# Stores and loads issued in pairs, and a reordered start and end, in a gated convolution on one core

### What is the reference?

```python
def _L0_conv_ref(x, w1, b1, wk, bk, b_adap, w_fuse, b_fuse):
    f = relu(_conv1x1(x, w1, b1))                     # 128 -> 32 channels
    pooled = x.reshape(N, C, 3, H // 3, 3, W // 3).max(axis=(3, 5))
    g = relu(_conv1x1(pooled, w1, b1))                # 9 gates per image and channel
    W_dyn = wk[...] * g[:, :, None, :, :] + bk[...]   # a 3x3 kernel for each image
    y = conv3x3(f, W_dyn, groups=N) + b_adap
    return _conv1x1(y, w_fuse, b_fuse)                # 32 -> 128 channels

x = x + _L0_conv_ref(group_norm(x, 32 groups), ...)   # x: 32 x 128 x 96 x 96, float32
```

### What does the change do?

From half 16 on, SP gives the two stores of an image and then the two loads for their slots, where it gave a store and a load by turns. At the start, the first image's four partial sums are reduced by VectorE (one, of both parts of the first half) and ScalarE (two), not by VectorE (two) and ScalarE (one). GpSimd folds the two partial sums of half 3 into one of half the length, which VectorE then reduces. The second image's gates get a place of their own in PSUM and are taken after the first half's third addition, and VectorE's strip maxima move by a place there. For the last image, its statistics are summed and taken one group later and GpSimd folds its weights ahead of the sum.

```diff
--- before.py
+++ after.py
@@ -56,6 +56,7 @@
 SUMPIX = HPIX // 4
 AHEAD = 3
 EARLY = 4
+PAIRED = 16
 
 
 REFS = 3
@@ -117,6 +118,7 @@
         c_ps = ctx.enter_context(nc.psum_tensor("c_ps", [P, 4, BANK], f32))
 
         gate_ps = c_ps[:, 3, 400:400 + TAPS + 1]
+        first_gate_ps = ab_ps[:, 3, 400:400 + TAPS + 1]
         stat_ps = c_ps[:, 3, 416:424]
         ref_ps = c_ps[:, 3, 440:440 + N]
         zb_ps = c_ps[:, 3, 432:433]
@@ -197,6 +199,10 @@
                     eng.wait_ge(x_loaded_low[h % SLOTS], 16 if h < SLOTS else 32)
 
 
+        def gate_of(n):
+            return first_gate_ps if n == 1 else gate_ps
+
+
         def stats_of(m):
             return stats[:, 2 if m == 0 else m % 2, :]
 
@@ -261,12 +267,18 @@
             with nc.allow_non_contiguous_dma(reason="the first pixel of each image"):
                 sp.dma_start(pixels[:], x_d.rearrange("n p w -> p n w")[:, :, 0]).then_inc(pixels_loaded, 16)
 
+
             for h in range(STEPS - GROUPED):
                 store(h)
                 if h == 0:
                     load(SLOTS)
-                elif 1 < h and h - 1 + SLOTS < STEPS:
+                elif 1 < h < PAIRED:
                     load(h - 1 + SLOTS)
+                elif h == PAIRED + 1:
+                    load(h - 2 + SLOTS)
+                if h > PAIRED and h % HALVES == 1 and h + SLOTS < STEPS:
+                    load(h - 1 + SLOTS)
+                    load(h + SLOTS)
             for h in range(STEPS - GROUPED, STEPS):
                 for g in range(GROUPS):
                     store_group(h, g)
@@ -283,15 +295,19 @@
                 here(pool, h, 2 * CROWS * j, 2 * CROWS * (j + 1))
                 if h == 2 and j == 0:
                     pool.wait_ge(first_by_dve, 1)
-                if h == 3 and j == 0:
-                    pool.wait_ge(first_by_act, 1)
-                if h == 3 and j == 1:
-                    pool.wait_ge(first_by_dve, 2)
+                if h == 3:
+                    pool.wait_ge(first_by_act, 1 + j)
                 nc.gpsimd.tensor_tensor(sums[h % 2][:, j * SUMPIX:(j + 1) * SUMPIX], quarter(h, 2 * j),
                                         quarter(h, 2 * j + 1), ALU.add).then_inc(summed, 1)
 
+
+            def fold_pair():
+                pool.wait_ge(summed, 2 * EARLY)
+                nc.gpsimd.tensor_tensor(sums[1][:, 0:SUMPIX], sums[1][:, 0:SUMPIX], sums[1][:, SUMPIX:2 * SUMPIX],
+                                        ALU.add).then_inc(summed, 1)
+
             def sums_before(h):
-                return 2 * min(h, EARLY) + 3 * max(h - EARLY, 0)
+                return 2 * EARLY + 1 + 3 * (h - EARLY)
 
             def sum_quarter(h, j):
                 if j == 1:
@@ -343,12 +359,16 @@
             for h in range(HALVES, EARLY):
                 pair(h, 0)
                 pair(h, 1)
+            fold_pair()
             for t in range(1, STEPS):
                 n, k = t // HALVES, t % HALVES
                 ahead = t + AHEAD < STEPS
+                last = t + AHEAD >= STEPS - 2
+                if last and k == 1 and n + 1 < N:
+                    fold_weights(n + 1)
                 if ahead:
                     sum_quarter(t + AHEAD, 1)
-                if k == 1 and n + 1 < N:
+                if not last and k == 1:
                     fold_weights(n + 1)
                 if ahead:
                     sum_quarter(t + AHEAD, 2)
@@ -371,14 +391,16 @@
                                      bias=ref[:, m:m + 1], scale=-1.0,
                                      accum_out=stats_of(m)[:, 4 + p:5 + p]).then_inc(squared, 1)
 
-            def first_total():
-                act.wait_ge(summed, 3)
-                part = sums[1][:, 0:SUMPIX]
-                nc.scalar.activation(part, part, ACT.Copy, accum_out=stats_of(0)[:, 1:2]).then_inc(first_by_act, 1)
+
+            def first_total(j):
+                act.wait_ge(summed, 3 + j)
+                part = sums[1][:, j * SUMPIX:(j + 1) * SUMPIX]
+                nc.scalar.activation(part, part, ACT.Copy, accum_out=stats_of(0)[:, 1 + j:2 + j]
+                                     ).then_inc(first_by_act, 1)
 
             def total(h):
                 wait(act, totalled, h - HALVES)
-                act.wait_ge(summed, 2 * EARLY + 3 * (h + 1 - EARLY))
+                act.wait_ge(summed, 2 * EARLY + 1 + 3 * (h + 1 - EARLY))
                 part = sums[h % 2][:, 0:SUMPIX]
                 nc.scalar.activation(part, part, ACT.Copy,
                                      accum_out=stats_of(h // HALVES)[:, h % HALVES:h % HALVES + 1]
@@ -413,7 +435,8 @@
             for h in range(HALVES):
                 square(h, 0)
                 square(h, 1)
-            first_total()
+            first_total(0)
+            first_total(1)
             square(2, 0)
             square(2, 1)
             act.wait_ge(f_zeroed, 1)
@@ -454,15 +477,14 @@
                 dve.wait_ge(zb_ready, 1)
 
 
-            def first_total(k):
-                part = sums[0][:] if k == 0 else sums[1][:, SUMPIX:2 * SUMPIX]
-                dve.wait_ge(summed, 2 if k == 0 else 4)
-                nc.vector.tensor_reduce(stats_of(0)[:, 2 * k:2 * k + 1], part, AX.X, ALU.add
-                                        ).then_inc(first_by_dve, 1)
+            def first_total():
+                dve.wait_ge(summed, 2)
+                nc.vector.tensor_reduce(stats_of(0)[:, 0:1], sums[0][:], AX.X, ALU.add).then_inc(first_by_dve, 1)
 
             def second_total(k):
-                dve.wait_ge(summed, 2 * (HALVES + k + 1))
-                nc.vector.tensor_reduce(stats_of(1)[:, k:k + 1], sums[k][:], AX.X, ALU.add).then_inc(totalled, 1)
+                dve.wait_ge(summed, 6 if k == 0 else 2 * EARLY + 1)
+                part = sums[0][:] if k == 0 else sums[1][:, 0:SUMPIX]
+                nc.vector.tensor_reduce(stats_of(1)[:, k:k + 1], part, AX.X, ALU.add).then_inc(totalled, 1)
 
             def strip_maximum(h, j):
                 m, p = h // HALVES, 3 * (h % HALVES) + j
@@ -492,10 +514,10 @@
 
             def take_gates(n):
                 dve.wait_ge(gates_summed, n + 1)
-                nc.vector.scalar_tensor_tensor(fbias[:], gate_ps[:, TAPS:TAPS + 1], -1.0, b1, ALU.mult,
+                nc.vector.scalar_tensor_tensor(fbias[:], gate_of(n)[:, TAPS:TAPS + 1], -1.0, b1, ALU.mult,
                                                ALU.add).then_inc(fbias_ready, 1)
                 dve.wait_ge(fbias_ready, n + 1)
-                g = gate_ps[0:CM, 0:TAPS].rearrange("p (q k) -> p q k", q=1).to_broadcast([CM, CHUNKS, TAPS])
+                g = gate_of(n)[0:CM, 0:TAPS].rearrange("p (q k) -> p q k", q=1).to_broadcast([CM, CHUNKS, TAPS])
                 at = tapsel[:, :].rearrange("p (q k) -> p q k", q=CHUNKS)[:, :, 0:TAPS]
                 nc.vector.tensor_scalar(at, g, fbias[0:CM, :], 0.0, ALU.add, ALU.max
                                         ).then_inc(tapsel_ready, 1)
@@ -511,24 +533,35 @@
                 part = group(h, g)
                 nc.vector.scalar_tensor_tensor(part, c_banks(h, g)[:, :, 0:GPIX], zbias[:], part, ALU.add,
                                                ALU.add).then_inc(c_added, 1)
+
+
+
+            def strips_due(t, g):
+                late = 1 if t == 1 else 0
+                return max(3 * EARLY, min(3 * (t + AHEAD) + g - late, 3 * STEPS))
+
+            def strips(t, g):
+                before = strips_due(t, g - 1) if g > 1 else strips_due(t - 1, 3)
+                for s in range(before, strips_due(t, g)):
+                    strip_maximum(s // 3, s % 3)
+                    if s % STRIPS == STRIPS - 1:
+                        pool_maxima(s // STRIPS)
 
             take_ref(0)
             for h in range(HALVES):
                 for j in range(3):
                     strip_maximum(h, j)
             pool_maxima(0)
-            first_total(0)
-            first_total(1)
+            first_total()
             take_zbias()
+            take_ref(1)
             take_stats(0)
-            take_ref(1)
             strip_maximum(2, 0)
             take_gates(0)
             strip_maximum(2, 1)
             strip_maximum(2, 2)
             for t in range(STEPS + 1):
                 n, k = t // HALVES, t % HALVES
-                ahead = t + AHEAD < STEPS
                 if t == 0:
                     for j in range(3):
                         strip_maximum(3, j)
@@ -539,29 +572,26 @@
                     pool_maxima(1)
                     continue
                 product(t - 1, 0)
-                if k == 1 and 1 < n + 1 < N:
+                if k == 1 and 1 < n + 1 < N - 1:
                     take_stats(n + 1)
                 add(t - 1, 0)
-                if ahead:
-                    strip_maximum(t + AHEAD, 0)
+                strips(t, 1)
                 product(t - 1, 1)
-                if t == 1:
-                    take_stats(1)
+                if k == 1 and n + 1 in (1, N - 1):
+                    take_stats(n + 1)
                 add(t - 1, 1)
```

(38 more changed lines are left out.)

### Where does the old version spend its time?

One profiled execution on the slowest core, in us unless ns is written; L12 is line 12 of the kernel. 1 busy time (PEld: TensorE's weight loads), 2 busy tenths in 40 slices (PEclk: granted clock), 3 DMA queues, 4 the chain that ended last, 5 costly groups with the idle time before them and its releaser, 6 DMA issues.

```text
span 740.8 us, 14308 instructions
## 1 busy us (share of the span) xinstructions
PE 628.8 (85%) x5738; PEld 257.2 (35%) x5738; DVE 687.9 (93%) x555; ACT 571.2 (77%) x708; POOL 572.5 (77%) x420
## 2 busy tenths in 40 slices
PE   1889989999998889888888888889888888889794
PEld 0333333333333333333333333333333333333341
DVE  6899999999999999989999999999999999999965
ACT  6778898888878877778878788778788777789730
POOL 6779888889788889787789777788777797797710
PEclk9999999999999999999999999999999999999998
DMA  9998999999999999999999999999999999999878
GB/s 359 423 358 324 398 414 432 427 430 429 426 432 430 429 429 428 431 428 431 429 431 427 426 424 428 424 427 421 431 422 423 427 417 394 425 425 417 345 274 293
DMA packets 31058, 303.53 MB, mean 410 GB/s; under 512 B 6736, under 2 KB 13200, under 8 KB 14096
## 3 DMA queue, kind: packets, MB, share of 16 engines
q1 hardware_dynamic: 30848, 302.48, 97.8%
q10 hardware_dynamic: 144, 0.13, 0.1%
HBM read 151.60 MB, written 150.99 MB: 408 GB/s over the span
## 4 chain that ended last, share of the span: by engine, by line
DMA 36%; DVE 35%; POOL 11%; PE 8%; issue 8%; ACT 1%; SPq 0%; DVEq 0%; POOLq 0%; ACTq 0%
DVE x_sb L512 19%; DMA x_out<-x_sb 18%; DMA x_sb<-x_in 17%; DVE strip_max L473 13%; POOL sums L304 10%; PE c_ps L625 3%; PE ab_ps L612 1%; PE ab_ps L601 1%; PE ab_ps L584 1%; DVE stats L465 1%; PE c_ps L645 1%; DVE tapw L505 1%; DVE stats L460 1%; DVE tapsel L500 0%; PE ab_ps L592 0%
## 5 line engine op out<-in xcount | busy, mean ns | idle before, releaser
L512 DVE SCALAR_TENSOR_TENSOR x_sb<-c_ps,zbias,x_sb 128x1536 f32<-128x1536 f32 x190 | 342.1, 1801 | 6.7 <-PE c_ps L625 6.7
L473 DVE TENSOR_REDUCE strip_max<-x_sb 128x3 f32<-128x1536 f32 x192 | 332.5, 1735 | 0.2 <-DMA x_sb<-x_in 0.2
L304 POOL TENSOR_TENSOR sums<-sums,x_sb 128x1152 f32<-128x1152 f32 x120 | 317.5, 2646 | 12.9
L370 ACT ACTIVATE squares<-x_sb,ref 128x2304 bf16<-128x2304 f32 x128 | 282.8, 2209 | 37.8 <-DMA x_sb<-x_in 33.4
L304 POOL TENSOR_TENSOR sums<-x_sb 128x1152 f32<-128x1152 f32 x60 | 159.8, 2663 | 78.3 <-DMA x_sb<-x_in 75.2
L625 PE MATMUL c_ps<-fields,tapw 32*128 32x384 f32 x1520 | 181.3, 531 | 12.9 <-DVE x_sb L512 12.2
L584 PE MATMUL ab_ps<-x_sb,w_fold 128*32 128x480 f32 (+2 forms) x1536 | 157.6, 536 | 25.1 <-ACT fields L409 24.4
L392 ACT ACTIVATE f_sb<-ab_ps,fbias 128x480 f32<-128x480 f32 (+1 forms) x192 | 115.8, 632 | 57.4 <-PE ab_ps L584 54.2
L612 PE MATMUL ab_ps<-s_sb,const_sb 32*128 32x384 f32 x1152 | 137.9, 488 | 9.9 <-ACT s_sb L399 9.9
L601 PE MATMUL ab_ps<-f_sb,stw 128*32 128x392 f32 x1152 | 139.4, 497 | 6.6 <-ACT f_sb L392 6.6
L612 PEld LDWEIGHTS ab_ps<-s_sb,const_sb 32*128 32x128 f32 x1152 | 71.6, 184 | 69.1 <-ACT s_sb L399 32.9
(11 more groups left out here) (50 smaller groups left out, 230.8 us busy)
## 6 DMA issues: line engine op xcount, KB each, us to landing
x_out<-x_sb SPq DMA_DIRECT2D x60, 2304.0 KB, 19.0
x_sb<-x_in SPq DMA_DIRECT2D x52, 2304.0 KB, 16.7
x_sb<-x_in SPq DMA_DIRECT2D x20, 1152.0 KB, 16.9
x_out<-x_sb SPq DMA_DIRECT2D x12, 768.0 KB, 4.9
x_sb<-x_in SPq DMA_DIRECT2D x6, 768.0 KB, 8.4
const_sb<-const_in SPq DMA_DIRECT2D x1, 352.5 KB, 10.5
const_sb<-const_in ACTq DMA_DIRECT2D x1, 128.0 KB, 5.1
w_sb<-w_in SPq DMA_DIRECT2D x1, 64.0 KB, 10.6
```

What stands on the lines that cost most here:

```text
L304: nc.gpsimd.tensor_tensor(to, quarter(h, 0) if j == 1 else to, quarter(h, j), ALU.add).then_inc(summed, 1)
L370: nc.scalar.activation(squares[:], half(h)[:, j * QPIX:(j + 1) * QPIX], ACT.Square, bias=ref[:, m:m + 1], scale=-1.0, accum_out=stats_of(m ...
L473: nc.vector.tensor_reduce(strip_max[:, p, :], blocks, AX.XY, ALU.max).then_inc(maxed, 1)
L512: nc.vector.scalar_tensor_tensor(part, c_banks(h, g)[:, :, 0:GPIX], zbias[:], part, ALU.add, ALU.add).then_inc(c_added, 1)
```

### How long did it take before?

| what | value |
|---|---|
| time, median of 3 runs | 744.78 us (743.81 to 745.48) |
| profiled execution, its own time | 742.58 us |
| its span | 740.8 us |
| VectorE (DVE) busy | 687.9 us, 93% |
| TensorE (PE) busy | 628.8 us, 85% |
| GpSimd (POOL) busy | 572.5 us, 77% |
| ScalarE (ACT) busy | 571.2 us, 77% |
| moved by DMA | 303.53 MB, mean 410 GB/s |
| chain that ended last | DMA 36%, DVE 35%, POOL 11%, PE 8%, issue 8% |
| wait of SP for a store ahead of a load | 339.9 us in 50 waits |

### What happened to the run time?

Change in run time: +0.84%.

The changed kernel took 750.52 us (median of 6 runs, 747.61 to 752.02) against 744.99 us of the kernel before (6 runs, 743.81 to 745.53): a ratio of 1.0084, with a 95% interval of 1.0066 to 1.0102. It is slower by 5.5 us. The forecast was 738.0 us.

What follows compares the result with a forecast made beforehand. The prediction took the DMA engines to bound most of the run, with VectorE and TensorE setting the end. Sum: 744.8 - 5.6 (earlier load) - 1.2 (start), moved weight fold nothing, = 738.0 us; range 733.0 to 742.8.

Steps and rivals of the forecast that it cites:

- Over most of the run the DMA engines set the pace: Middle of the run, 160 to 400 us: DMA engines bound it, share 1.01 at 429 GB/s; one half costs 11.22 us.
- Pairing changes no byte, so I expect no other rate in the middle: Middle of the run: pairs of stores and loads change only the order of transfers, so the DMA rate stays the same.
- The queue should not run dry, since at each issue one whole transfer is still in it: DMA queue at each issue in the paired stretch: one whole transfer still queued, so no idle time was expected.
- The prediction's own way to a slower kernel: SP's wait for a pair's second store empties the queue (3.3 us), earlier landing lost: 746.9 us; chance of slower 0.09.
- The load that the chain passes through, that of an image's second half, lands one transfer earlier, minus 5.6 us: Load of an image's second half: goes out ahead of one store it stood behind before, saving 5.6 us.
- So the whole tail should move by that transfer, once: After the last loads, where VectorE and TensorE set the end: everything comes 5.6 us earlier, once, not per image.
- The start gains 1.2 us: Start: part of the first totals leaves VectorE and the second image's gates come later, so first stores come sooner; minus 1.2 us.

### Why was the prediction wrong?

The kernel became slower, 750.5 against 745.0 us, where 738.0 us was forecast. The main cause: with the two stores of an image and then its two loads given in pairs, each load is given with one transfer ahead of it in the queue, where it had two with stores and loads by turns, and the packets of a pair's second load then take longer. The transfers alone, without any computing, took 728.7 us in pairs and 719.2 us by turns, and 720.9 us in pairs whose loads were given some five transfers ahead. With the pairs alone changed, the kernel took 751.8 us against 743.4; with all but the pairs changed, 742.2 us. So runs of the whole kernel show that the pairs are the cause; that it is the number of transfers ahead was run with the transfers alone, and for the whole kernel it is argued from there.

Step by step:

- **"Over most of the run the DMA engines set the pace": right.** The changed kernel with one load put back in its old turn gave VectorE 6.2 us more in one stretch, and its ratio to the kernel before stayed at 1.0084.
- **"Pairing changes no byte, so I expect no other rate in the middle": wrong, and the step that failed.** In 160 to 400 us the rate was 429 GB/s before and 415 after, while the DMA engines were busy all the time (a share of 1.01 and of 1.00). From the first landing of a pair of loads to the second it took 6.20 us, against 5.5 for a transfer at full rate. The kernel before lost time between its transfers too, so the difference is smaller than 0.7 us a pair: an image's four transfers took 22.54 us before and 22.81 after, and 21.86 by turns and 22.42 in pairs with the transfers alone.
- **"The queue should not run dry, since at each issue one whole transfer is still in it": right as it stands, and no protection.** The DMA share stayed at 1.00. But one transfer ahead was too little for a load behind a load. The prediction's own way to a slower kernel, 746.9 us, had SP held up and the queue empty for 0.15 us in each pair, and the earlier landing lost. What the trace shows is no idle time but slow packets at full share, 0.51 us per engine around a pair's second load.
- **The load that the chain passes through, that of an image's second half, lands one transfer earlier, minus 5.6 us: the order moved, and nothing was gained.** Counted by place in the list, the 113th whole transfer (60 loads and 53 stores) landed at 648.4 us before and at 655.6 after, 7.1 us later. The load of the second half of image 29 (of images 0 to 31) was the 113th before and is the 112th after; it landed at 650.0 us against 648.4, only 1.6 later, so against its queue it did come 5.5 us earlier. But the image's first half landed at 643.9 against 637.2, and GpSimd sums both. The two halves now land 6.1 us apart where they were 11.2 apart, and GpSimd needs 8.2 us for one. The prediction followed the chain through the second half's load and did not ask what would be last once that came sooner.

GpSimd in time, before and then after (columns: start us, busy us, engine, line, operation, tiles, count, and the idle time before with what ended it):

```profile
648.51 2.65 POOL L304 TENSOR_TENSOR sums<-x_sb 128x1152 f32<-128x1152 f32 x1 [0.28 <-DMA x_sb<-x_in]
651.31 5.42 POOL L304 TENSOR_TENSOR sums<-sums,x_sb 128x1152 f32<-128x1152 f32 x2
```

```profile
644.00 2.68 POOL L320 TENSOR_TENSOR sums<-x_sb 128x1152 f32<-128x1152 f32 x1 [2.93 <-DMA x_sb<-x_in]
...
649.49 5.45 POOL L320 TENSOR_TENSOR sums<-sums,x_sb 128x1152 f32<-128x1152 f32 x2
654.89 2.68 POOL L320 TENSOR_TENSOR sums<-x_sb 128x1152 f32<-128x1152 f32 x1
657.71 5.43 POOL L320 TENSOR_TENSOR sums<-sums,x_sb 128x1152 f32<-128x1152 f32 x2
```

Before, the last half's sum starts as soon as its load has landed. After, it starts at 654.89, 4.9 us after its load, and with no wait for a DMA: GpSimd is still at the first half. The sums begin 6.4 us later (654.89 less 648.51), and the span is 6.6 us longer. The chain of waits after the change says the same, with six sums in a row behind the load that lands at 643.94:

```profile
616.84 16.21 DMA x_out<-x_sb
633.07 10.87 DMA x_sb<-x_in
644.00 2.68 POOL sums L320
...
652.28 5.29 POOL sums L320 x2
657.71 2.64 POOL sums L320
660.50 2.66 POOL sums L320
...
665.00 0.90 PE c_ps L655 x8
```

So the account has two parts. The queue was 7.1 us late by that point, and of the 5.5 us that the earlier place brought, 4.8 were lost behind GpSimd (4.9 us of delay, where it was 0.1): 7.1 - 5.5 + 4.8 = 6.4. Of the 7.1 us, 1.1 were there before the first pair (the 38th transfer landed at 228.9 us against 227.8). The kernel with the pairs alone changed was as late there, 228.8 us, with the start of the kernel before, so this part is not laid to the change. The rest came up while the pairs ran, with 394 slow packets against 138. By the same figures, with a queue on time the earlier landing would have brought some 0.7 us and not 5.6; this is an estimate from the two traces, and no run tried it.

- **"So the whole tail should move by that transfer, once": right in kind, the tail moved with the last loads.** From the third addition of half 57 to that of half 63 it took 56.2 us before (678.9 to 735.1) and 56.1 after (685.3 to 741.4).
- **The start gains 1.2 us: not shown.** In the profiled executions the third addition of half 0 ended at 47.7 us against 50.7, but that of half 2 at 72.3 against 72.4. TensorE's granted clock was 0.94 in 45 to 60 us where it was 1.00 before, so part of the stretch ran at 1.2 GHz. The start and end changed alone gave a ratio of 0.9994 (0.9969 to 1.0020), so 1.2 us is neither shown nor excluded.

The undisturbed stretches ran at 429 to 432 GB/s. The Trainium skill, "DMA: Bandwidth & Descriptors", section "Where 436 GB/s comes from", puts the fabric's ceiling at 435 GB/s and says that for transfers between HBM and SBUF a limit of some 358 GB/s binds, which is half of what the two cores of an HBM stack have. The trace agrees with the first figure, and on this one core the second did not bind: with the transfers alone, 432 GB/s were moved between HBM and SBUF for 200 us on end.

### What carries over to other kernels?

When a queue is saturated, what order its transfers have can still change its rate: look at the rate beside the share, not at the share alone, and at the number of transfers that are ahead of each one when it is given (time from issue to landing, divided by the time of one transfer, less one for the transfer itself). A new order that waits for later completions makes that number smaller. Here it went from two by turns to one in pairs, which cost 9.5 us over 20 pairs with the transfers alone, some 0.5 us a pair. And when one load of a pair is brought forward, ask which of its partners then comes last, and whether the engine that reads both has the time between them that it had.

### What did the runs show of the hardware?

- A packet of 18432 bytes took 686 ns at the median in every kernel with these transfers, and by turns without computing 3 of 9,485 between 230 and 640 us took over 900 ns. In pairs with a short queue it was 315, up to 0.2 us per engine within a single us, just after a pair's first load had landed. While the engines compute they come by turns too: 138 in the trace of the kernel before, and 280 in an execution of 749.7 us of the changed kernel with its pairs put back to turns.
- With the transfers alone, the short queue does not do it by itself: a pair's first load, behind a store and with one transfer ahead too, follows at 5.45 us. Nor do loads in a row alone: given far ahead they follow at 5.51 us. Both together gave 6.03. What in the chip links the two is open; no run shows it.
- The 16 engines do not end a transfer together. From the first engine's landing to the last's it took some 8 us in the kernel before, 3.1 us in the changed one, 4.2 us with transfers alone by turns, 2.9 in pairs with a short queue and 5.0 in pairs with a long one. The Trainium skill, "DMA: Bandwidth & Descriptors", section "Queues, rings and completion order", says that each engine takes the descriptors of its own ring in order. Engines that run on ahead of each other by more than a transfer, 8 us against 5.5, agree with it. With the transfers alone the slow packets came with the smallest spread, but that execution by turns with 280 of them had a spread of 8.6 us, so a small spread is not what they always need. The spread was not changed by itself, and whether it plays a part is open.
